# Layer work six steps later in a tridiagonalization, and row sums by one product

## The edit

The numbers of the steps in which the portions begin (moments, row sums, variance, scales, layers) are each raised by six. The row sums of `adj` are computed once, in 128 columns, where the same product was made four times into 512 columns; ScalarE repeats them four times as it copies them out.

```diff
-    SUMS, SQUARES, ROWSUM, VARIANCE, SCALES, LAYERS, PERIOD, EACH = 0, 16, 33, 40, 48, 49, 4, 4
+    SUMS, SQUARES, ROWSUM, VARIANCE, SCALES, LAYERS, PERIOD, EACH = 6, 22, 39, 46, 54, 55, 4, 4
...
         if t == ROWSUM and part:
             for wait in (w_loads, b_loads):
                 pe.wait_ge(*wait)
-            for at in parts:
-                mm = T.matmul(bank[4][0:1, at], ones[:, 0:1], adjT[:], start=True, stop=True)
-            mm.then_inc(summed, 1)
+            T.matmul(bank[4][0:1, 0:N], ones[:, 0:1], adjT[:], start=True, stop=True).then_inc(summed, 1)
...
         if t == ROWSUM + 1:
             a.wait_ge(summed, 1)
-            S.activation(rowsum4[:], bank[4][0:1, :], ACT.Copy).then_inc(rows_ready, 1)
+            S.activation(rowsum4[:].rearrange("p (b n) -> p b n", n=N),
+                         bank[4][0:1, 0:N].unsqueeze(1).to_broadcast([1, GROUP, N]), ACT.Copy).then_inc(rows_ready, 1)
```

## What the kernel has to compute

```python
x = x + L0_gnn(layernorm(x), adj, ...)   # two graph layers, then LSTMs over windows
x = x + L0_ffn(layernorm(x), ...)        # mixture of 8 experts
x = x + L1_gnn(layernorm(x), adj, ...)   # deg - A, normalized; _, U = eigh(L_norm); layers between U.T and U
x = x + L1_ffn(layernorm(x), ...)        # LSTM over 128 positions

# the start of L0_gnn: what the changed code computes
h = relu(einsum('ts,bsh->bth', adj, x @ Wg0 + bg0))
h = relu(einsum('ts,bsh->bth', adj, h @ Wg1 + bg1))
```

## The kernel as it stood

| | before |
|---|---|
| median of 3 runs | 2025.95 us |
| lowest, highest | 2018.52, 2028.94 us |
| profiled execution: its time, its span | 2030.38, 2028.6 us |
| mean granted clock of TensorE | 0.839 |
| busy, share of the span: TensorE, VectorE, ScalarE | 87%, 65%, 46% |
| tridiagonalization, first and last row made (L301) | 16.3 and 469.7 us |

### One profiled run, no edit

The page is one execution under the profiler, slowest core; times in us unless marked ns, Lnnn a source line. Parts: engine busy times, 40 slices in busy tenths (PEclk is TensorE's granted clock), DMA queues, the critical chain, the costliest instruction groups (busy, mean ns, idle before and its releaser), DMA issues. The chain is left out here.

```text
span 2028.6 us, 28228 instructions
## 1 busy us (share of the span) xinstructions
PE 1764.9 (87%) x7005; PEld 1116.3 (55%) x7005; DVE 1323.0 (65%) x5422; ACT 930.3 (46%) x2523; POOL 318.0 (16%) x732
## 2 busy tenths in 40 slices
PE   4999999995675688899966999999999768999998
PEld 3777677773222244322354777777776554555554
DVE  3666665557888879787486888884155584444443
ACT  2673555542642343333211666666666632333332
POOL 1222222220000000000010333333333010100000
PEclk6555776665987899899966999999999876999999
DMA  5000000000000000000000000000000000000000
GB/s 171 1 1 1 1 1 1 1 1 0 0 0 0 0 1 0 0 0 1 10 32 0 1 0 0 0 0 0 0 1 1 1 1 0 11 11 21 10 10 21
DMA packets 14558, 16.04 MB, mean 8 GB/s; under 512 B 1780, under 2 KB 11768, under 8 KB 13816
## 3 DMA queue, kind: packets, MB, share of 16 engines
q1 hardware_dynamic: 14456, 14.95, 2.7%
HBM read 10.75 MB, written 4.19 MB: 7 GB/s over the span
## 5 line engine op out<-in xcount | busy, mean ns | idle before, releaser
L1320 PE MATMUL psum<-wide,Wih 128*128 128x512 f32 (+1 forms) x504 | 323.4, 759 | 119.8 <-DVE win_o L1374 61.5
L1593 PEld LDWEIGHTS psum<-Whh,hT 128*128 128x128 f32 x2048 | 248.3, 192 | 61.7 <-issue 55.4
L1593 PE MATMUL psum<-Whh,hT 128*128 128x128 f32 x2048 | 249.3, 275 | 0.0
L1576 PE MATMUL psum<-wide,Wih 128*128 (+1 forms) x516 | 242.7, 593 | 1.1 <-PEq L1500 1.1
L1320 PEld LDWEIGHTS psum<-wide,Wih 128*128 128x128 f32 x504 | 103.3, 209 | 249.2 <-issue 100.6
L1624 ACT ACTIVATE scaled<-psum,weight 128x128 f32<-128x128 f32 x512 | 145.9, 369 | 125.4 <-PE psum L1593 125.4
L1645 POOL TENSOR_TENSOR total<-total,scaled 128x512 f32<-128x512 f32 x112 | 142.7, 1274 | 245.2 <-ACT scaled L1624 245.2
L233 PE MATMUL psum<-tab 128*128 128x256 f32 x312 | 170.7, 649 | 0.0
L1610 ACT ACTIVATE hT<-psum,b 128x512 f32<-128x512 f32 x258 | 167.5, 695 | 6.9 <-PE psum L1576 5.8
L1323 PE MATMUL psum<-win_o,Whh 128*128 128x512 f32 (+1 forms) x288 | 137.5, 560 | 0.0
L1772 PEld LDWEIGHTS psum<-lstm_state,lstm_V 128*128 128x128 f32 x768 | 99.4, 196 | 68.6 <-DVE lstm_state L1844 55.4
(11 more groups left out here) (545 smaller groups left out, 3234.7 us busy)
## 6 DMA issues: line engine op xcount, KB each, us to landing
out<-x SPq DMA_DIRECT2D x16, 256.0 KB, 3.4
tab<-in_tables SPq DMA_DIRECT2D x1, 1378.5 KB, 6.0
Wih<-in_Wih SPq DMA_DIRECT2D x1, 1024.0 KB, 5.5
Whh<-in_Whh SPq DMA_DIRECT2D x1, 1024.0 KB, 7.6
Wih<-in_W SPq DMA_DIRECT2D x1, 1024.0 KB, 6.1
Whh<-in_W SPq DMA_DIRECT2D x1, 1024.0 KB, 8.1
L_gnn_Wg<-in_L_gnn_Wg SPq DMA_DIRECT2D x2, 64.0 KB, 5.2
L_gnn_W<-in_L_gnn_W SPq DMA_DIRECT2D x2, 64.0 KB, 3.2
```

The source lines that it names most:

```text
L1320: mm = T.matmul(bank[4 * j + gate][:, 0:cols], wih[:, w], at(p, batches, count, i * 2 + j, s), start=True, stop=s == 0)
L1576: T.matmul(bank[2 * (n % 2) + c][:, :], prm["W1"][:, e * HIDDEN + c * N:e * HIDDEN + (c + 1) * N], xnT[:, bass.ds(g, 1), :].rearrange("p a ...
L1593: mm = T.matmul(bank[4 + e % 2][:, at], hT[e % 2][c][:, at], prm["W2"][:, w:w + DIM], start=c == 0, stop=c == 1)
```

## Measured

Run time stayed within half a per cent, down by 0.37%.

| | before | after |
|---|---|---|
| median of 20 runs each | 2026.47 us | 2018.55 us |
| lowest, highest | 2017.21, 2030.27 | 2007.75, 2026.88 |
| profiled execution: its time, its span | 2030.38, 2028.6 | 2019.06, 2017.3 |
| mean granted clock | 0.839 | 0.836 |

The ratio is 0.9963 with a 95% interval of 0.9948 to 0.9978: 7.9 us by the medians, 4.5 to 10.5 us by the interval, where 16.4 us were forecast. In the two profiled executions the span fell by 11.3 us: the one before lay 3.9 us above the median of its kernel and the one after 0.5, so this pair shows 3.4 us more of a gain than the medians. In what follows, medians leave out runs more than 1.5% above the fastest of their kernel, which are 1 of 6 for the kernel before ended behind the tridiagonalization, 1 of 5 with the moments alone moved, and 2 of 6 with the wait kept.

What follows compares the result with a forecast made beforehand. The change was taken to act in the tridiagonalization's serial chain of 126 steps in the first 470 us. Stall 15.0 plus row sums 1.4 gave 16.4 us, 2025.95 to 2009.6 us, range 1998 to 2020.

Steps and rivals of the forecast that it cites:

- The row sums: Step with the four products takes 5.22 us against 3.33; three of the four go, three quarters of 1.9, 1.4 us gained.
- the stall that went away: ScalarE's wait for x before step 1's root, 15.77 us; root runs near 20.4 instead of 35.44, 15.0 us off the chain.
- the loads keep their time: The loads were to keep their place and time, x landing at 33.98 us as before.
- the wait does not come back in step 6: Step 6's sums would begin near 37.1 us, after x has landed, so no stall there.
- the move of the layers costs nothing: The 66 steps with layers keep number and work, ending at step 120 of 126, inside the loop: nothing for the move.
- the clock's part: TensorE's granted clock in the layers' steps and behind could fall otherwise, either way; no term in the 16.4 us sum.
- this way to no gain: Strongest way to no gain: layers' 230 us at clock 0.62 throughout, not about 0.67; gives all back, about 2028 us.
- a price for 0.62: Layers' 230 us at 0.62 instead of about 0.67: 230 x (0.67/0.62 - 1), 18.5 us lost.

## Review

### Why the prediction was wrong

The main cause of the measured outcome is the stall that went away: ScalarE no longer waits for x in front of the second square root, and step 0 takes 3.48 us for 18.36. That was forecast as 15.0 us and measured as 14.9. With the kernel ended after the tridiagonalization, so that nothing else is in the time, the change gained 14.3 us (489.07 to 474.80). With only the moments moved six steps and the row sums made once, the whole kernel ran in 2012.11 us, 15.4 below the kernel before. The forecast that the loads keep their time, and that the wait does not come back in step 6, held: x had landed at 33.98 before, and in the kernel after its first sum ran at 40.6 without a wait.

The row sums were forecast at 1.4 us and measured at 1.3, the step that makes them taking 3.90 us for 5.22.

The step that failed is the sentence that the move of the layers costs nothing, and with it a sum that put the clock's part at zero. The kernel with only the moments moved differs from the changed one only in the steps of variance, scales and layers, and was 6.5 us faster (2012.11 to 2018.57; 0.5 to 10.3 by the scatter of the runs). The step was off in two ways.

First, the six steps are not exchanged at par. A step without layers becomes shorter as the matrix shrinks. The square roots of two steps in front of the layers in the kernel after, and of two at the end of the kernel before:

```profile
188.28 0.39 ACT L259 ACTIVATE h<-xs,h 128x1 f32<-128x1 f32 x1 [1.03 <-DVE products L306]
191.52 0.39 ACT L259 ACTIVATE h<-xs,h 128x1 f32<-128x1 f32 x1 [1.03 <-DVE products L306]
```

```profile
455.14 0.39 ACT L259 ACTIVATE h<-xs,h 128x1 f32<-128x1 f32 x1 [0.77 <-DVE products L306]
458.12 0.39 ACT L259 ACTIVATE h<-xs,h 128x1 f32<-128x1 f32 x1 [0.77 <-DVE products L306]
```

They take 3.24 and 2.98 us. Steps with layers at half clock do not shrink, since TensorE alone sets them and its work stays the same. Six of them from step 80 and six from step 96 of the kernel after (length, then busy time of TensorE, its weight loads, VectorE, ScalarE, GpSimd, then granted clock, DMA share, GB/s):

```profile
291.13:318.06 26.93, 26.93 (x86) 19.21 (x86) 12.92 (x86) 11.92 (x37) 4.91 (x24) 0.50 0.00 1
349.03:375.96 26.93, 26.93 (x85) 19.20 (x85) 12.52 (x86) 11.90 (x36) 4.85 (x24) 0.50 0.00 1
```

So the change buys six plain steps ahead of the layers, 19.5 us, and gives up six behind them, 17.7 to 18.1: it loses 1.5 to 1.8 us. With 14.9 and 1.3 gained that makes 14.4 to 14.6 us, which is what the stretches ahead of the layers and behind them show.

Second, the granted clock of TensorE in the layers' steps took back most of the rest, 14.6 less 7.9 or 8.9 (the two timings of the changed kernel), that is 6 to 7 us. It goes between its two levels, 1.2 and 2.4 GHz, and the steps follow it. Some kernels were ended early, behind the tridiagonalization (the loop) or behind the experts' routing. In one profile of each kernel, two of the changed one, the 66 steps took

| layers' steps | clock | us |
|---|---|---|
| as before, whole; ended behind the routing; ended behind the loop | 0.68; 0.71; 0.69 | 239.2; 231.7; 237.3 |
| changed, whole, two profiles | 0.66; 0.67 | 242.1; 241.2 |
| changed, ended behind the routing; behind the loop | 0.69; 0.69 | 237.1; 237.7 |
| changed, with the stall kept, whole; ended behind the loop | 0.69; 0.71 | 234.7; 233.3 |
| only the moments moved, whole; ended behind the loop (the slowest of its runs, 477.9 us) | 0.71; 0.68 | 233.1; 240.1 |

That the difference between 14.6 and 11.5 us in the first pair of profiles is this clock is shown: the windows give 2.9 us more in these steps, at 0.66 for 0.68, with the same 950 products. But one program alone scatters by as much: the kernel before, ended behind the loop, took 485.76 us in a run at a mean clock of 0.630 and 489.39 in one at 0.609. So no single pair of profiles gives the mean loss.

The clocks of the runs speak for the same cause. In the whole kernels timed side by side the mean clock was 0.8398 over 21 runs of the kernel before and 0.8384 over 12 of the changed one; the kernel before with 14.6 us at 0.50 taken out would have 0.8423. Over the 32 runs of the changed kernel a clock lower by 0.01 went with 14.6 us more, so 0.0039 less is about 5.7 us, where 5.7 (14.6 less 8.9) were missing. This is an estimate from scattered runs, and it does not say in which stage the clock was lost. The profiles of five whole kernels do point at one: what stands behind the loop took 1556.9 to 1559.1 us in them, the layers' steps 233.1 to 242.1. That the mean loss of the 20 runs is this clock is therefore likely, but not shown. The prediction had this way to no gain in it, but as an accident that could go either way, with a price for 0.62. The 0.66 that came is part of the way there. That price, 18.5 us, let the time follow the clock in full proportion; four steps that take 17.81 us at 0.50 take 11.04 at 1.00, a factor of 1.6 and not 2, so it was too high.

Why the changed kernel gets the lower clock is not settled; the lengths of the table overlap between the old place of the layers and the new. The later place of the layers cost 6.5 us in the whole kernel without the stall (2018.57 and 2012.11) and 4.7 with it (2029.57 and 2027.31, the 1.3 us of the row sums, and 1.1 by which the stall kept is shorter than the old one), but only 1.9 where the kernel ends behind the loop. That the stall's idle time would have brought it back a better clock is not shown either. The changed kernel with the wait for x put back into step 0 took 11 us more in all (2029.57 to 2018.57), where the part ahead of the layers grew by 13.6, which leaves 2 to 3 us for such an effect, less than the scatter.

The Trainium skill, in TensorE: Matmul & The Clock Gate, section "What's actually happening", says that the gate's state follows from how busy TensorE has been, and that activity releases the throttle. By that rule a loop with less idle time should have had at least the same clock, and the forecast could have kept the clock out. The trace does not agree in the first place: between the first root and the layers TensorE was busy for 183.60 of 187.43 us in the kernel after and the clock was 0.50. On the second the pairs of profiles differ: without the stall's idle time the layers' clock was 0.66 for 0.68 in the whole kernels, and 0.69 in both where they end behind the loop.

The range of 1998 to 2020 us held the measured 2018.55, by its upper end. The measured gain of 0.37% lies in the band that was given 0.18, and not above 0.5%, which was given 0.77 with the clock's part put at zero.

### What to carry to other kernels

A wait for a load at the head of an in-order engine's program costs what it costs the chain, and this can be read off two rows; moving only that work, with the row sums made once, gave 15.4 us in the whole kernel. Move no more than has to move: six steps more for the layers bought nothing and cost 1.1 to 1.8 us in the lengths of the plain steps, and 6.5 as timed, with an interval of 0.5 to 10.3. Where TensorE is busy nearly all the time and its clock goes between two levels, an identical stretch of work differed by 10 us of 240 between variants of a program, and whole runs of one program by 19 us. A forecast there needs that as a term of its range, and a gain of less is to be timed whole, in many runs.

### What the runs showed of the hardware

- TensorE's clock fell to 1.2 GHz at 16 to 18 us of the span and stayed there until the layers' steps had begun, in the kernel before and in the one after. Ahead of the fall TensorE had been busy for 0.51 of the 3 us from 13 to 16 before, and for 1.53 of the 4 us from 13 to 17 after. In the kernel after, whose windows these are (columns as above), it was busy for 163.90 of the 167 us from 39 to 206:

```profile
17.60:39.00 21.40, 20.68 (x63) 15.04 (x62) 15.01 (x85) 7.38 (x24) 5.41 (x24) 0.50 0.95 263
39.00:206.00 167.00, 163.90 (x494) 120.60 (x493) 115.69 (x698) 102.50 (x459) 42.95 (x197) 0.50 0.04 11
206.00:212.00 6.00, 6.00 (x20) 3.90 (x19) 2.39 (x16) 2.34 (x7) 1.15 (x7) 0.50 0.00 0
212.00:216.00 4.00, 3.67 (x12) 2.23 (x12) 2.13 (x14) 1.65 (x6) 0.91 (x5) 0.67 0.01 2
```

It first rose 6 to 10 us into the layers' steps, and in the kernel before 18 us into them, at 219. Ahead of that TensorE had run the chain's products and those whose result nobody reads, and then the first products of the layers.

- The same loop, with not one instruction changed in it, had other clocks in its layers' steps in three programs that differ only behind it: 0.68, 0.71 and 0.69 in one profile each. That the end of the program does this is not shown, as the runs of one program differ too: with the kernel before ended behind the loop, 485.76 us at a mean clock of 0.630, and 489.39 at 0.609. The five runs of the changed kernel ended there lay within 1.1 us of each other.
